# Four graph layers in one kernel: layer 1's first two maxima blocks from the high parts alone, the first of them placed among layer 0's last sums

## The edit

Layer 1's first block moves from behind layer 0 into layer 0's second-last step, and the second block stands ahead of layer 1's first step. For head 0 and head 1 and the first half of the keys, `S1` multiplies 32 rows (the high parts) and not 96, so its maxima are those of the high parts' products; the scores themselves still use all rows. The copies of a stack's first 32 rows signal semaphores of their own. `QP`, `QL`, `NR` and `T` of layer 1's first half come one step earlier; the layer norm of its second half comes inside layer 1, with its key projection at step 3 instead of 1. Layer 0's values move from ahead of its first step into it and behind it. Some warm products are added in layers 2 and 3 and taken out ahead of layer 1.

```diff
-EXTRA_S1 = (3, 5, 7, 9, 11, 13)
+EXTRA_S1 = (6, 8, 10, 12)
-L1_BEFORE = ((4, ("NR", 1, 0)), (5, ("T", 1, 0)), (6, ("QP", 1, 0), ("QP", 0, 0)), (7, ("QL", 1, 1, 0)),
-             (8, ("QL", 1, 0, 0)))
+L1_BEFORE = ((3, ("NR", 1, 0)), (4, ("T", 1, 0)), (5, ("QP", 1, 0), ("QP", 0, 0)), (6, ("QL", 1, 1, 0)),
+             (7, ("QL", 1, 0, 0)))
...
-    put(*s1(0, 0, 3, 0), ("TURN", 3), *s1(0, 0, 0, 1), *s1(0, 0, 1, 1), *s1(0, 0, 2, 1), ("V", 0, 0), *s1(0, 0, 3, 1))
-    put(("MX", 0, 0), ("QK", 0, 0, 1), ("QL", 0, 1, 0), ("M", 0, 0), ("QL", 0, 1, 1), ("VL", 0, 0), ("QL", 0, 0, 1))
+    put(*s1(0, 0, 3, 0), ("TURN", 3), *s1(0, 0, 0, 1), *s1(0, 0, 1, 1), *s1(0, 0, 2, 1), *s1(0, 0, 3, 1))
+    put(("MX", 0, 0), ("QL", 0, 1, 0), ("QL", 0, 1, 1), ("QK", 0, 0, 1), ("M", 0, 0), ("QL", 0, 0, 1))
...
-    beside[1] += [("V", 0, 1), ("VL", 0, 1)]
+    beside[0] += [("V", 0, 0), ("VL", 0, 0)]
+    beside[2] += [("V", 0, 1), ("VL", 0, 1)]
...
+    beside[steps + 1] += [*first, ("MX", 1, 0, 0)]
...
-            put(("OUT", 0, hf), ("LN", 1, hf), ("RT", 1, hf))
+            put(("OUT", 0, hf))
+            if hf == 0:
+                put(("LN", 1, 0), ("RT", 1, 0))
...
-    (u, b, first), *rest = blocks()
-    put(("WARM", 4, S2_BANK))
-    for item in first:
-        put(item, ("WARM", 2, S2_BANK))
-    put(("MX", 1, u, b), ("NR", 1, 1))
-    slots = [(s, part) for s in range(-1, steps) for part in (0, 2, 1) if part < 2 or s in EXTRA_S1]
+    put(("M", 1, 0, 0), *second, ("MX", 1, 1, 0))
+    tail[0] += [("M", 1, 1, 0)]
+    where = iter([(s, part) for s in range(steps) for part in (0, 2, 1) if part < 2 or s in EXTRA_S1])
...
-    put(*opening, ("M", 1, 0, 0))
-    mid[0] += [("V", 1, 0)]
-    tail[0] += [("VL", 1, 0), ("T", 1, 1)]
-    mid[1] += [("QP", 1, 1)]
-    tail[1] += [("QL", 1, 1, 1)]
+    mid[0] += [("LN", 1, 1), ("V", 1, 0)]
+    tail[0] += [("VL", 1, 0)]
+    mid[1] += [("RT", 1, 1), ("NR", 1, 1)]
+    mid[2] += [("T", 1, 1)]
+    mid[3] += [("QP", 1, 1)]
+    tail[3] += [("QL", 1, 1, 1)]
...
-            put(("V", 3, 0), ("SA", 3, 0), *open_first, ("MC", 3, 2), ("WARM", 4, spare))
+            put(("V", 3, 0), ("SA", 3, 0), ("WARM", 8, spare), *open_first, ("MC", 3, 2), ("WARM", 2, spare))
...
-        put(("MB", layer, 4), ("MB", layer, 5), ("WARM", 4 if layer == 2 else 0, spare), ("C", layer, 1), ("CB", layer, 1))
+        put(("MB", layer, 4), ("MB", layer, 5), ("WARM", 9 if layer == 2 else 0, spare), ("C", layer, 1), ("CB", layer, 1))
...
+            if (layer, s) == (2, 2 * T - 1):
+                put(("SC", 3, 0))
...
-                        .then_inc(st_in[i][hf], 16)
+                        .then_inc((st_in if n else st_top)[i][hf], 16)
...
-                stack(i, hf, high_r[i][hf], (0, 1) if i == 0 else (0, 2))
+                stack(i, hf, high_r[i][hf], (0,))
...
+                stack(i, hf, high_r[i][hf], (1,) if i == 0 else (2,))
                 sp.wait_ge(qk_ready, nth("QL", 1, i, hf))
...
-                    pe.wait_ge(st_in[0][hf], 3 * 16)
-                    pe.wait_ge(st_in[1][kh], 3 * 16)
-                    pe.matmul(bk, st_q[0:S1_ROW1, h, tile_cols(u // HEADS * HT + t)], st_k[0:S1_ROW1, h, cols_of(kh)],
+                    rows = DH if u < 2 and kh == 0 else S1_ROW1
+                    pe.wait_ge(st_top[0][hf], 16)
+                    pe.wait_ge(st_top[1][kh], 16)
+                    if rows == S1_ROW1:
+                        pe.wait_ge(st_in[0][hf], 2 * 16)
+                        pe.wait_ge(st_in[1][kh], 2 * 16)
+                    pe.matmul(bk, st_q[0:rows, h, tile_cols(hf * HT + t)], st_k[0:rows, h, cols_of(kh)],
                               start=True, stop=True)\
```

More of the change, by code:

```diff
@@ L105, in make_schedule @@
     put(*s1(0, 0, 0, 0), ("MASK", 2), *s1(0, 0, 1, 0), ("TURN", 1), *s1(0, 0, 2, 0), ("TURN", 2), ("MASK", 3))
-    put(*s1(0, 0, 3, 0), ("TURN", 3), *s1(0, 0, 0, 1), *s1(0, 0, 1, 1), *s1(0, 0, 2, 1), ("V", 0, 0), *s1(0, 0, 3, 1))
-    put(("MX", 0, 0), ("QK", 0, 0, 1), ("QL", 0, 1, 0), ("M", 0, 0), ("QL", 0, 1, 1), ("VL", 0, 0), ("QL", 0, 0, 1))
+    put(*s1(0, 0, 3, 0), ("TURN", 3), *s1(0, 0, 0, 1), *s1(0, 0, 1, 1), *s1(0, 0, 2, 1), *s1(0, 0, 3, 1))
+    put(("MX", 0, 0), ("QL", 0, 1, 0), ("QL", 0, 1, 1), ("QK", 0, 0, 1), ("M", 0, 0), ("QL", 0, 0, 1))
     put(("MASK", HT))
     steps = 2 * T
+    (_, _, first), (_, _, second), *rest = blocks()
     beside = {s: [] for s in range(steps + LAG)}
-    beside[1] += [("V", 0, 1), ("VL", 0, 1)]
+    beside[0] += [("V", 0, 0), ("VL", 0, 0)]
+    beside[2] += [("V", 0, 1), ("VL", 0, 1)]
     for i in range(HT):
@@ L141, in make_schedule @@
     tail = {s: [] for s in range(steps + LAG)}
-    (u, b, first), *rest = blocks()
-    put(("WARM", 4, S2_BANK))
-    for item in first:
-        put(item, ("WARM", 2, S2_BANK))
-    put(("MX", 1, u, b), ("NR", 1, 1))
-    slots = [(s, part) for s in range(-1, steps) for part in (0, 2, 1) if part < 2 or s in EXTRA_S1]
-    where = iter(slots)
-    opening = []
+    put(("M", 1, 0, 0), *second, ("MX", 1, 1, 0))
+    tail[0] += [("M", 1, 1, 0)]
+    where = iter([(s, part) for s in range(steps) for part in (0, 2, 1) if part < 2 or s in EXTRA_S1])
     for u, b, items in rest:
@@ L153, in make_schedule @@
             s, part = next(where)
-            (opening if s < 0 else (tail if part == 1 else mid)[s]).append(item)
-        (opening if s < 0 else (tail if part == 1 else mid)[s]).append(("MX", 1, u, b))
+            (tail if part == 1 else mid)[s].append(item)
+        (tail if part == 1 else mid)[s].append(("MX", 1, u, b))
         later = [("M", 1, u, b)] + ([("RS", u)] if u < HEADS and b == 1 else [])
         tail[s + 1] += later
-    put(*opening, ("M", 1, 0, 0))
-    mid[0] += [("V", 1, 0)]
-    tail[0] += [("VL", 1, 0), ("T", 1, 1)]
-    mid[1] += [("QP", 1, 1)]
-    tail[1] += [("QL", 1, 1, 1)]
+    mid[0] += [("LN", 1, 1), ("V", 1, 0)]
[4 more added lines that the diff above has]
+    tail[3] += [("QL", 1, 1, 1)]
     mid[4] += [("V", 1, 1)]
@@ L240, in make_schedule @@
                 put(*{12: [("ELU", 0), ("LN", 3, 0), ("RT", 3, 0)], 13: [("NR", 3, 0), ("T", 3, 0)],
-                      14: [("SC", 3, 0)], 15: [("SV", 3, 0), ("SB", 3, 0)]}.get(s, []))
+                      15: [("SV", 3, 0), ("SB", 3, 0)]}.get(s, []))
         if layer == 2:
@@ L410, in build @@
         raw_ready, v3_ready = sem("raw_ready"), sem("v3_ready")
+        st_top = [[sem(f"st_top_{name}_{hf}") for hf in range(2)] for name in "qk"]
         st_in = [[sem(f"st_{name}_{hf}") for hf in range(2)] for name in "qk"]
@@ L647, in key_scores @@
                         pe.wait_ge(x_out, nth("OUT", 0, 1))
-                    pe.wait_ge(st_in[0][hf], 3 * 16)
-                    pe.wait_ge(st_in[1][j // 2], 3 * 16)
+                    for copied, copies in ((st_top, 1), (st_in, 2)):
+                        pe.wait_ge(copied[0][hf], copies * 16)
+                        pe.wait_ge(copied[1][j // 2], copies * 16)
                     for i in range(2):
@@ L1426, in constants @@
                 pool.memset(v0[:, :, D:VW], VSCALE).then_inc(rows_set, 1)
+                pool.wait_ge(rows_set, 1)
+                pool.memset(st_k[S1_ROW1:S1_ROW1 + 1].rearrange("p h c -> p (h c)"), SHIFT).then_inc(blank, 1)
             def constants1():
-                pool.wait_ge(rows_set, 1)
-                pool.wait_ge(ln_ready, HT * nth("NR", 0, 1))
-                pool.memset(st_k[S1_ROW1:S1_ROW1 + 1].rearrange("p h c -> p (h c)"), SHIFT).then_inc(blank, 1)
                 pool.wait_ge(blank, 5)
+                pool.wait_ge(masked, 2)
                 pool.memset(ident_s1[:], 0.0).then_inc(blank, 1)
@@ L1481, in scale_values @@
                     pool.wait_ge(c_ready, nth("C", 2, 0))
+                else:
+                    pool.wait_ge(sink_s, 1)
                 if hf == 1:
```

## The program it belongs to

```python
h = jnp.maximum(_layernorm(x), 0.0);  x = x + L0(h, adj)   # one head, scores (h Ws)(h Wt)^T
h = jnp.maximum(_layernorm(x), 0.0);  x = x + L1(h, adj)   # 4 heads of 32, scores q k^T / sqrt(32)
h = jnp.maximum(_layernorm(x), 0.0);  x = x + L2(h, adj)   # scores leaky_relu(s1_i + s2_j)
h = jnp.maximum(_layernorm(x), 0.0);  x = x + L3(h, adj)   # the same kind of scores
# in each layer: where(adj > 0, scores, -big), softmax over the neighbours, times values

# L1
Q, K, V = (proj(Wq), proj(Wk), proj(Wv))
scores = jnp.einsum('bhnd,bhmd->bhnm', Q, K) / np.sqrt(HEAD_DIM)
scores = jnp.where(adj, scores, -jnp.inf)
attn = jax.nn.softmax(scores, axis=-1)
out = jnp.einsum('bhnm,bhmd->bhnd', attn, V)
return out.transpose(0, 2, 1, 3).reshape(b, n, 128) @ Wo.T + bo
```

## Where the time went without the edit

| what | value |
| --- | --- |
| time, median of 3 runs | 238.49 us (237.34 to 247.96) |
| the profiled execution: its own time | 237.47 us |
| the profiled execution: span of its slowest core | 235.7 us |
| spans of the 8 cores | 231.4 to 235.7 us |
| mean granted TensorE clock of the 8 cores | 0.967 to 0.991 of full |
| TensorE matmul busy | 195.8 us (83%) |
| VectorE busy | 181.9 us (77%) |
| ScalarE busy | 114.9 us (49%) |
| GpSimd busy | 72.4 us (31%) |

### Its profile

The page is one execution under the profiler, slowest core; times in us unless marked ns, Lnnn a source line. Parts: engine busy times, 40 slices in busy tenths (PEclk is TensorE's granted clock), DMA queues, the critical chain, the costliest instruction groups (busy, mean ns, idle before and its releaser), DMA issues.

```text
span 235.7 us, 5140 instructions; the slowest of 8 cores (231.4 to 235.7 us)
## 1 busy us (share of the span) xinstructions
PE 195.8 (83%) x1833; PEld 137.2 (58%) x1833; DVE 181.9 (77%) x533; ACT 114.9 (49%) x205; POOL 72.4 (31%) x69
## 2 busy tenths in 40 slices
PE   6757698788788889998989879998779996899692
PEld 6424365555544545554646437667567885589592
DVE  2998679396586777999886995959988959599852
ACT  2355274516136656774564535716454543446350
POOL 4340011212106374774875637831210000000000
PEclk9999799999999999999999979999979999799998
DMA  4999000000500101000000000000000000000011
GB/s 115 254 343 246 4 0 3 0 3 0 135 3 22 49 0 67 3 1 3 0 4 3 0 0 3 4 0 4 0 0 0 3 0 4 0 0 3 15 31 45
DMA packets 7896, 8.07 MB, mean 34 GB/s; under 512 B 1472, under 2 KB 6848, under 8 KB 7872
## 3 DMA queue, kind: packets, MB, share of 16 engines
q1 hardware_dynamic: 7872, 7.75, 11.4%
HBM read 5.65 MB, written 0.52 MB: 26 GB/s over the span
## 4 chain that ended last, share of the span: by engine, by line
PE 45%; DVE 25%; issue 11%; POOL 5%; ACT 5%; DMA 4%; SPq 2%; DVEq 0%; ACTq 0%; POOLq 0%
PE bank L826 8%; DVE junk L1250 6%; POOL p_lo L1447 4%; PE bank L609 4%; DVE junk_g L1323 3%; PE bank L652 3%; PE bank L653 3%; PE bank L802 3%; DMA adj_sb<-in_adj 3%; DVE mask_a L1238 2%; PE bank L704 2%; PE bank L586 2%; DVE p_lo L1256 2%; PE bank L795 2%; PE bank L620 2%
## 5 line engine op out<-in xcount | busy, mean ns | idle before, releaser
L1447 POOL TENSOR_TENSOR p_lo<-p 128x1024 f16<-128x1024 f32 (+1 forms) x29 | 52.0, 1800 | 58.7 <-ACT p L954 58.6
L954 ACT ACTIVATE p<-bank 128x1024 f32<-128x1024 f32 (+1 forms) x48 | 42.0, 880 | 29.0 <-PE bank L653 16.8
L826 PE MATMUL bank<-v,adj_sb 128*128 128x129 f32 x256 | 34.4, 281 | 2.2 <-ACT adj_sb L992 2.2
L1250 DVE CUSTOM_DVE_ANT_0 junk<-bank,mask_a 128x512 bf16<-128x512 f32 x40 | 27.0, 687 | 8.3 <-PE bank L609 6.4
L1250 DVE CUSTOM_DVE_ANT_0 junk<-bank,mask_a,mx 128x512 bf16<-128x512 f32 x40 | 29.2, 747 | 5.5 <-PE bank L609 3.7
L826 PEld LDWEIGHTS bank<-v,adj_sb 128*128 128x128 f32 x256 | 30.9, 192 | 3.4 <-issue 1.9
L992 ACT ACTIVATE adj_sb<-adj_sb,s_col 128x512 f32<-128x512 f32 x32 | 22.4, 721 | 17.2 <-DVE adj_sb L1361 17.0
L1361 DVE SCALAR_TENSOR_TENSOR adj_sb<-adj_sb,s_fall,bank 128x512 f32<-128x512 f32 x32 | 23.1, 743 | 6.8 <-PE bank L802 6.8
L652 PE MATMUL bank<-mask_t,ident_b 128*128 128x512 bf16 x64 | 24.7, 386 | 3.4 <-issue 2.8
L609 PE MATMUL bank<-st_k,st_q 96*128 96x512 f16 x64 | 23.2, 381 | 3.0 <-DMA st_q<-low_r 1.7
L653 PE MATMUL bank<-st_q,st_k 97*128 97x512 f16 x64 | 24.8, 387 | 0.0
(11 more groups left out here) (168 smaller groups left out, 364.3 us busy)
## 6 DMA issues: line engine op xcount, KB each, us to landing
adj_sb<-in_adj SPq DMA_DIRECT2D x8, 512.0 KB, 10.7
x_sb<-in_x SPq DMA_DIRECT2D x2, 256.0 KB, 4.3
st_k<-high_r SPq DMA_DIRECT2D x4, 128.0 KB, 3.2
st_q<-high_r SPq DMA_DIRECT2D x4, 128.0 KB, 3.4
out<-x_sb SPq DMA_DIRECT2D x2, 256.0 KB, 2.3
w_v<-in_v SPq DMA_DIRECT2D x4, 64.0 KB, 7.0
st_k<-low_r SPq DMA_DIRECT2D x2, 128.0 KB, 3.2
st_q<-low_r SPq DMA_DIRECT2D x2, 128.0 KB, 3.0
```

The costliest lines, as they stand in the source:

```text
L826: last = pe.matmul(bank[:, bk, col:col + VW], p_gat[:, s % 4, tile_cols(n)], values[:, kt], start=first, stop=(kt == T - 1), skip_group_ch ...
L954: act.activation(p32[:, at, 0:width], flat, ACT.Exp, scale=scale).then_inc(exp_done, 1)
L1250: dve.tensor_tensor_reduce(junk[:, nth("S1", layer, u, t, kh) % WK], bk, mask_a[:, hf * HT + t, cols_of(kh)], 1.0, least, ALU.add, ALU.max ...
L1447: pool.tensor_tensor(p_lo[:, at, cols], p32[:, at, cols], p_hi[:, at, cols], ALU.subtract)\
```

## On the chip

The edit cost 0.88% of the run time.

| | kernel before | changed kernel |
| --- | --- | --- |
| time, median of 20 runs each | 237.41 us | 240.06 us |
| ratio, 95% interval | | 1.0088 (1.0067 to 1.011) |
| mean span of the 8 cores, profiled executions | 233.6 us | 235.4 us |
| mean of the cores' granted clock, 70 to 80 and 80 to 90 us | 1.00 and 1.00 | 0.92 and 0.83 |

The change makes the kernel 0.9% slower, where 235.4 us was forecast. In some executions one or more cores run longer at a lower clock: the ratio leaves these out (so it is not the quotient of the two medians), and the profiled execution of the changed kernel was one of them, with 240.4 us and a clock of 0.948 on core 1 and 233.6 to 236.4 us on the other seven. Its timelines are therefore shown of core 7, beside core 7 or core 3 of the kernel before, and where a difference of few microseconds matters a mean over all eight cores is taken.

What follows compares the result with a forecast made beforehand. Where the change acts, TensorE was taken to be waiting, not working. 3.2 us from the early block less 1.2 leaves 2.0; 2.0 + 0.7 + 0.4 = 3.1 us gained, giving 235.4 us, range 232.3 to 238.4 us.

Steps and rivals of the forecast that it cites:

- what the late projection gives back: Layer 1's second-half key projection, moved from step 1 to step 3: charged 1.2 us, leaving 2.0 of the 3.2 us.
- The strongest way to the other side: Early products hold TensorE ahead of layer 0's last sums, step 4 stalls some 4 us, never won back: about 239.5 us.
- The join: Layer 0 into layer 1: early first block runs under layer 0's last sums, first exponential at about 67 us, 3.2 us earlier.
- The front of layer 0: Start of layer 0: values leave it, whose low part was 0.69 us of the chain; gain counted as 0.7 us.
- The warm products of layer 2: Layer 2: five added warm products fit in the 2.28 us idle stretch and may hold the clock, gain 0.4 us.

## Review

### Why the prediction was wrong

The forecast was 235.4 us: 3.1 us (1.3%) off 238.49 us, which was the median of three executions of the kernel before (over twenty it takes 237.41 us). Measured was a loss of 0.9% (ratio 1.0067 to 1.011), 240.06 us. The main cause is that the second half of layer 1's keys is projected too late for the products that need it. In the changed kernel the projection stands at step 3, and the first product that reads its copies in the middle of step 4. TensorE stood idle for 3.5 to 3.6 us there on every core, with everything behind that product in its list, and went on partly at the halved clock: from the exponential of step 4 to that of step 5 it took 8.2 us against 2.6 in the kernel before. With those products alone put one step later the wait fell to 0.8 to 2.0 us and the loss was gone (237.0 us, ratio 0.9979); with norm and projection alone put back to their old places it was gone too (237.1 us, 0.9964). With the products one step later and the norm and projection one step earlier, all else as changed, no wait for a copy was left and the kernel took 233.4 us, 1.65% under the kernel before instead of 0.9% over. The late projection alone, put into the kernel before, made a wait of 1.1 us and cost 0.7%.

- **The step that failed: what the late projection gives back.** The forecast had the parts right: 6.3 us from the projection to the landing of its low copy, and a consumer one step behind. It then charged 1.2 us. Measured were 6.1 us (73.95 to about 80.1 us) and a charge of 5.5 us in that one step (a lead of 2.64 us became a lag of 2.91). The 1.2 us do not follow from those parts: only the distance from producer to consumer in TensorE's list covers the way, and the steps there are 2.6 to 2.9 us long, so 6.3 less one step leaves some 3.5 us of waiting, which is what came (3.5 to 3.6). An earlier entry into layer 1 covers none of it, since projection and consumer both move with their steps. And what follows a wait was left out: on core 7 the first product behind it, the values' projection and the weighted sums took 2.9 us (80.20 to 83.09), not the 1.55 us of the kernel before (83.53 to 85.08), most of it at the halved clock.
- **The strongest way to the other side** was named as early products that hold up layer 0's last sums, together with a full stall in step 4 that costs some 4 us and is never won back: 239.5 us. The stall is what happened, with 5.5 us; the join itself held (below).
- **The second half's norm was given no price.** Before, its statistics ran while TensorE waited for the copies ahead of layer 1's first product. Inside the steps its last part came under a GpSimd operation (2.17 us and not 1.11), and TensorE waited 0.7 to 0.9 us for it on every core; from the exponential of step 0 to that of step 4 it took 12.44 us against 11.09.
- **The join.** 3.2 us were forecast for the early block. From layer 0's last exponential to layer 1's first it took 8.47 us against 11.50: 3.0 us. This step held. But the same change moved the first half's transposes a step earlier in layer 0, and TensorE reached them before the norm they read was done: it waited 1.87 us for it on core 7, and from the exponential of layer 0's step 12 to that of step 15 it took 7.74 us against 5.85. That took 1.9 us and was not in the sum. Four cores kept the full clock there and needed 6.92 us; the four that fell to the lower level needed 8.4 to 8.6. The fastest variant, at 233.4 us, still has this loss (8.1 us in the mean).
- **The front of layer 0** was sized at 0.7 us, for the values; the first exponential came 3.4 us earlier. What came beyond was not foreseen: GpSimd's memset, which the change also moves, was not in the sum. With the memset put early alone in the kernel before, the first exponential came 1.25 us sooner; the rest, 2.1 us by difference, belongs to the values and the order of the joins and was not run alone.
- **The warm products of layer 2** were given 0.4 us. With layers 2 and 3 put back as before, the stretch from layer 1's last exponential to the end was 0.8 us longer in the mean (84.8 against 84.0), a difference that the runs can't tell from none.

On the clock, the Trainium skill, page "TensorE: Matmul & The Clock Gate", section "HAM oscillation — how this bites in real kernels", describes products that start cold, that is at the lower clock, because TensorE waited for a DMA before them. The trace agrees: behind the 3.6 us for the copy the granted clock of the stretch was 0.83 on all eight cores.

### What to carry to other kernels

When engines walk one list in order, measure the way from producer to consumer in time (here 6.1 us for projection, split and copy) and compare it with the work that stands between the two in the consumer's list, not with how early the whole stage starts. A lead of 4 us at the entry of a stage did not help, because the chain and its consumer moved together. When an item is moved out of a gap, the distances behind it have to be set again: here two moves by one step each turned a loss of 0.9% into a gain of 1.65%. And an early gain has to be followed to the end: of 1.45 us won by putting GpSimd's memset early alone nothing was left in the median.

### What the runs showed of the hardware

A GpSimd memset of one row (4096 f16, 3.51 us) that ran beside VectorE's conversion of the adjacency to a mask stretched that conversion from 0.69 us to 2.1 to 4.1 us on the eight cores; on core 3 both started at 9.64 us and the mask ended 0.54 us behind the memset (13.69 and 13.15 us). On the other seven, where the mask began 0.9 to 1.9 us behind the memset, it ended 0.55 or 0.56 us behind it as well. With the memset at 3.32 us it took 0.69 us. That fits a VectorE instruction that stood still until the memset was done, rather than one that ran slower. The Trainium skill, page "SBUF — State Buffer", section "SBUF: two separate sides", calls the port pair of the two engines "an **exclusive lock**, not a bandwidth split". The trace agrees, also for the norm pieces under a GpSimd subtraction: of the four on core 7 the first took 1.41 us and ended 0.09 us behind it, the other three 0.33 us each. Not every VectorE instruction was held: in the fastest variant (233.4 us) a masked maximum that began at 67.85 us, inside a subtraction that ran from 67.49 to 69.38 us, ended at 68.51 us.

The granted clock of a core also differed by where its waits fell: with the wait for the copy shortened to 0.8 to 2.0 us the mean clock of 70 to 90 us was no better (0.83 and 0.92) than with 3.5 us (0.92 and 0.83), and core 7 has the key projection at 1.91 us, two products that took 1.12 us in the changed kernel, ahead of that wait. In the changed kernel, too, four cores stood at 0.50 for some 3 us before the long wait began (core 5 from 73 to 75 us, behind idle stretches of 0.85, 0.79 and 0.61 us), and all eight again behind it. Of the changed kernel's variants only the one in which norm and copy both came in time kept 1.00 from 70 to 90 us. Which of the shorter waits brought the clock down was not tried.
